# A flamingo layer on Trainium2: front from a transposed copy of x, first heads stacked within SBUF, heads in pairs, weight steps subtracted in PSUM

### What does this kernel compute?

```python
# per batch element: x (256, 512), ctx (256, 256), pos (256, 2); 32 heads of 16; I = 1408
def xattn(x, ctx, pos, Wq, Wkv, Wout, bout):
    q = x @ Wq;  k, v = split(ctx @ Wkv)            # 32 heads of 16
    q, k = rope(q, pos), rope(k, pos)
    w = softmax(q @ k.T / 4)
    return (w @ v) @ Wout + bout

def ffn(x, w_gate, w_up, w_down, up_idx, down_idx):
    # weight rows and token rows are scaled by max|row| / 448 and rounded to float8_e4m3 steps
    g = qlinear(fp8(x), fp8(w_gate))[:, down_idx]
    u = qlinear(fp8(x), fp8(w_up))[:, down_idx]
    t = silu(g) * u
    return qlinear(fp8(t), fp8(w_down))

x = x + tanh(g_xattn) * xattn(layernorm(x), ctx, pos, ...)
x = x + tanh(g_ffn)   * ffn(layernorm(x), ...)
```

### Which lines change?

- A transposed copy of x is an input of its own. The column means come from a matmul with ones, VectorE subtracts them from the transposed x, and the reciprocal deviation is multiplied into the q rotation tables; the eight f32 transposes and ScalarE's two copies go. The weights of q and k are loaded in halves, and the gathers start behind them.
- The first four heads of both stacks are filled by DMAs straight from the parts in SBUF. The other heads go through DRAM by quads (four heads), and equal terms that stand side by side are filled by one DMA. The second half's rotation and split are moved behind the first pairs' maxima.
- The loop runs over 16 pairs of heads: one maximum over 128x1024 and one exponential over 128x1024 a pair, with the logits in two banks and the transposed logits in two.
- A weight unit's step is bf16; VectorE does its scaling and floor and the sum of all units. TensorE transposes the f32 sum and subtracts the bf16 step by a second matmul with minus the identity, in PSUM; GpSimd's subtraction and floors go. `BY_POOL` is empty. The gathered rows stand in a ring of 6, and all 15 units are done by slot 17 of the loop.

```diff
-K_TERMS = (0, 2, 1, 1, 0, 0)
+K_TERMS = (2, 1, 0, 1, 0, 0)
...
-UNITS = ["gu"] * 7 + ["d"] + ["gu"] * 2 + ["d"] + ["gu"] * 2 + ["d"] * 2
+UNITS = ["gu"] * 8 + ["d"] + ["gu"] * 2 + ["d"] + ["gu"] + ["d"] * 2
...
-GU_RING = 4
+GU_RING = 6
+STEP_RING = 4
...
+MAX_AT = [-1, 1, 3, 4, 5, 6, 7, 8, 9, 10, 11, 12, 13, 14, 15]
+SUM_AT = [0, 2, 4, 5, 6, 7, 8, 9, 10, 11, 12, 13, 14, 15, 16]
+TURN_AT = [1, 3, 5, 6, 7, 8, 9, 10, 11, 12, 13, 14, 15, 16, 17]
+BY_POOL = ()
...
-LAG = 2
+LAG = 1
...
+        def direct_move(c, term, m):
+            row = term * HD + m * HALF
+            dst = stack[c][row:row + HALF, 0:QUAD].rearrange("j hh n -> j (hh n)")
+            return dst, parts[c][0:HALF * QUAD, 0, C_TERMS[c][term], m]
...
+            for part in range(PARTS):
+                move("k", part, (0, 1))
+            for part in range(PARTS):
+                move("q", part, (0,))
+            for part in range(PARTS):
+                save("k", 0, part)
+            for part in range(PARTS):
+                save("q", 0, part)
+            for quad in range(DIRECT, HALF_QUADS):
+                for c in "kq":
+                    for part in range(PARTS):
+                        fan_out(c, quad, part)
...
-                nc.gpsimd.tensor_tensor(unit_cols(u, w_q), unit_rows(u).rearrange("p w d -> p (w d)"), unit_steps(u),
-                                        ALU.subtract).then_inc(w_quant, 1)
...
+            pool.wait_ge(idx_in, 16)
+            pool.wait_ge(wq_in[1], 16)
+            gather(0)
             third_part("k", 0)
+            gather(1)
+            pool.wait_ge(stacked["q"][0], 16 * moves_of(Q_TERMS, 0))
+            for n in range(2, GU_RING - 1):
+                gather(n)
...
-                for w in range(rows.shape[1]):
-                    done = nc.scalar.activation(step[:, w * cols:(w + 1) * cols], rows[:, w, :], ACT.Abs, scale=unit_numbers(u, w_shifted)[:, w:w + 1])
+                nc.scalar.activation(unit_steps(u), flat_rows(u), ACT.Abs, scale=STEP_SHIFT).then_inc(w_abs, 1)
...
+                for w in range(factor.shape[1]):
+                    half = step[:, w * cols:(w + 1) * cols]
+                    nc.vector.tensor_scalar(half, half, factor[:, w:w + 1], STEP_FLOOR, ALU.mult, ALU.max).then_inc(w_floored, 1)
...
+            mean = ps[:, MEAN_BANK, 0:N].unsqueeze(1).broadcast_to([P, DK, N])
+            nc.vector.scalar_tensor_tensor(out=xcT[:], in0=mean, scalar=-1.0 / D, in1=xT_sb, op0=ALU.mult, op1=ALU.add).then_inc(xcT_set, 1)
...
+            nc.vector.tensor_tensor(q_tables[:], tables[:], ps[:, RSTD_BANK, 0:N].unsqueeze(1).broadcast_to([P, 2, N]), ALU.mult).then_inc(q_tables_set, 1)
...
-            for s in range(OUT_SLOT + 1):
-                inverses(s)
-                if s < H:
+            for s in range(PAIRS + LAG + 2):
+                if s < PAIRS:
                     dve.wait_ge(s_full, s + 1)
-                    if s >= QUAD:
-                        dve.wait_ge(st_full, s - QUAD + 1)
+                    if s >= 2:
+                        dve.wait_ge(st_full, s - 1)
...
+                if s == 0:
+                    rope("k", 1)
+                if s == 1:
+                    rope("q", 1)
+                if s == 2:
+                    first_rest("k", 1)
+                if s == 3:
+                    first_rest("q", 1)
...
                 for b in range(blocks):
-                    mm = nc.tensor.transpose(ps[:, turn_bank(u, n)].bitcast(BF16)[:, b * P:(b + 1) * P], q[:, (b0 + b) * P:(b0 + b + 1) * P], ident_bf[:])
+                    turned = ps[:, turn_bank(u, n), b * P:(b + 1) * P]
+                    src = slice((b0 + b) * P, (b0 + b + 1) * P)
+                    nc.tensor.matmul(turned, rows[:, src], ident[:], start=True, stop=False, is_transpose=True)
+                    mm = nc.tensor.matmul(turned, step[:, src], minus_bf[:], start=False, stop=True)
...
-            def logits(head):
+            def logits(pair):
+                if pair:
+                    pe.wait_ge(max_done, pair)
...
+                    if s == 0:
+                        pe.wait_ge(v_set, QT)
+                    if s % 2 == 0:
                         for c in "qk":
-                            pe.wait_ge(stacked[c][s // HH], 16 * TERMS)
+                            pe.wait_ge(stacked[c][s // 2], 16 * moves_of(C_TERMS[c], s // 2))
                     logits(s)
```

More of the change, by code:

```diff
@@ L116, with runs_of, moves_of @@
 WARMING, WARMING_H, WARMING_T, WARMING_TURN = 12, 14, 9, 3
+T_PIECES = [(0, 5), (5, IK - 5)]
 CHUNKS = [(lo, min(512, I - lo)) for lo in range(0, I, 512)]
-def terms_of(terms, part):
-    return [t for t, of in enumerate(terms) if of == part]
+def runs_of(terms, part):
+    runs = []
+    for t, of in enumerate(terms):
+        if of == part:
+            if runs and runs[-1][1] == t:
+                runs[-1] = (runs[-1][0], t + 1)
+            else:
+                runs.append((t, t + 1))
+    return runs
+def moves_of(terms, quad):
+    if quad < DIRECT:
+        return 2 * len(terms)
+    return sum(len(runs_of(terms, part)) for part in range(PARTS))
 def at(slots, s):
@@ L275, in flamingo_layer @@
         saved = {c: [[sem(f"{c}_saved{half}{part}") for part in range(PARTS)] for half in range(HALVES)] for c in "qk"}
-        stacked = {c: [sem(f"{c}_stacked{half}") for half in range(HALVES)] for c in "qk"}
+        stacked = {c: [sem(f"{c}_stacked{quad}") for quad in range(QUADS)] for c in "qk"}
         s_full, max_done, st_full, exp_done = sem("s_full"), sem("max_done"), sem("st_full"), sem("exp_done")
@@ L389, in load_down, with move @@
                 sp.dma_start(d_rows[n], a["w_down"][n * P:(n + 1) * P, :]).then_inc(d_in[n], 16)
-            WRITTEN = (1, 3, 4)
+            def move(c, part, ms):
+                sp.wait_ge(split[c][0], WRITTEN[part])
+                for term, of in enumerate(C_TERMS[c]):
+                    if of == part:
+                        for m in ms:
+                            dst, src = direct_move(c, term, m)
+                            sp.dma_start(dst, src).then_inc(stacked[c][0], 16)
             def save(c, half, part):
+                first = 0 if half else DIRECT
@@ L396, in save @@
                 sp.wait_ge(split[c][half], WRITTEN[part])
[L397 to L404, removed]
@@ L407, in _ @@
[L407 to L428, removed]
+                for m in range(2):
+                    dst = scratch[c][half, part, first:HALF_QUADS, m].rearrange("g j hh n -> g (j hh) n")
+                    sp.dma_start(dst, parts[c][first * HALF * QUAD:P, half, part, m]).then_inc(saved[c][half][part], 16)
@@ new lines, in fan_out @@
+            def fan_out(c, quad, part):
+                half, g = divmod(quad, HALF_QUADS)
+                sp.wait_ge(saved[c][half][part], 32)
+                src = scratch[c][half, part, g].rearrange("m j hh n -> (m j) (hh n)")
+                for lo, hi in runs_of(C_TERMS[c], part):
+                    dst = stack[c][lo * HD:hi * HD, quad * QUAD:(quad + 1) * QUAD].rearrange("d hh n -> d (hh n)")
+                    sp.dma_start(dst, src.unsqueeze(0).broadcast_to([hi - lo, HD, QUAD * N])).then_inc(stacked[c][quad], 16)
@@ new lines, in _ @@
+            sp.dma_start(wout_sb[:], a["wout"].rearrange("(k p) n -> p k n", p=P)).then_inc(wout_in, 16)
+            for c in "kq":
+                for part in range(PARTS):
+                    save(c, 1, part)
+            for quad in range(HALF_QUADS, QUADS):
+                for c in "kq":
+                    for part in range(PARTS):
+                        fan_out(c, quad, part)
+            for n, pair in enumerate(DOWN_PAIRS):
+                if n:
+                    sp.wait_ge(max_done, pair)
+                    load_down(n)
@@ L588, in _ @@
             first_part("q", 0)
             second_part("q", 0)
-            first_part("k", 1)
-            second_part("k", 1)
-            first_part("q", 1)
+            for part in range(PARTS):
+                act.wait_ge(split["q"][0], WRITTEN[part])
+                for term, of in enumerate(Q_TERMS):
+                    if of == part:
+                        dst, src = direct_move("q", term, 1)
+                        nc.scalar.dma_start(dst, src).then_inc(stacked["q"][0], 16)
+            for t in range(QT):
+                act.wait_ge(v_projected, t + 1)
+                act.wait_ge(ones_set, 2)
+                nc.scalar.copy(v_aug[:, t, :, 0:HD], ps[:, V_BANKS[t]].rearrange("p (h d) -> p h d", d=HD)).then_inc(v_set, 1)
@@ L614, in exponentials @@
+            def exponentials(pair):
+                act.wait_ge(st_full, pair + 1)
+                if pair >= QUAD:
+                    act.wait_ge(pv_done, pair // 2 - 1)
+                first = 2 * pair % (2 * QUAD)
+                nc.scalar.activation(pT[:, first:first + 2].rearrange("p h k n -> p (h k n)"), ps[:, T_BANK:T_BANK + 2].rearrange("p h n -> p (h n)"), ACT.Exp,
                                      scale=HD ** -0.5).then_inc(exp_done, 1)
```

(98 more changed lines are left out.)

462 lines of the change are left out of this document (215 added, 247 removed).

### Where does the old version spend its time?

How to read it: one execution, slowest core, us unless ns; L and a number is a source line. 1 busy time by engine, 2 the same in 40 slices (tenths; PEclk the granted TensorE clock), 3 DMA queues, 4 the chain that set the end, 5 groups by cost and what they waited for, 6 DMA issues and landing times.

```text
span 179.4 us, 3030 instructions; the slowest of 8 cores (172.4 to 179.4 us)
## 1 busy us (share of the span) xinstructions
PE 117.8 (66%) x812; PEld 78.2 (44%) x812; DVE 142.6 (79%) x264; ACT 83.1 (46%) x134; POOL 92.8 (52%) x60
## 2 busy tenths in 40 slices
PE   4428999004589425959636867669983989634792
PEld 4416883003355304726424445543432943433362
DVE  1365889602999269999995999999699999999953
ACT  0036522500866607455461856959325825655110
POOL 2085223460297716945958696485317029957500
PEclk9957999655857995586955799995799699999579
DMA  3888589797789950316305500000004600000003
GB/s 80 185 263 243 180 127 261 156 182 228 170 170 160 316 231 2 119 33 246 119 0 208 234 2 2 4 0 0 0 0 137 251 0 0 0 0 4 4 0 117
DMA packets 9706, 19.88 MB, mean 111 GB/s; under 512 B 1470, under 2 KB 4952, under 8 KB 9305
## 3 DMA queue, kind: packets, MB, share of 16 engines
q1 hardware_dynamic: 7545, 13.00, 28.1%
q0 software_dynamic: 1584, 5.77, 10.5%
q10 hardware_dynamic: 560, 0.92, 2.2%
HBM read 17.57 MB, written 2.11 MB: 110 GB/s over the span
## 4 chain that ended last, share of the span: by engine, by line
PE 23%; issue 21%; DMA 19%; DVE 17%; POOL 11%; ACT 4%; SPq 3%; DVEq 1%; POOLq 0%; ACTq 0%
POOL w_q L481 7%; DMA gu_rows<-in_w_gu,idx_sb 6%; DMA k_scratch<-pT 5%; DMA q_stack<-q_scratch 5%; PE ps L1192 4%; DMA idx_sb<-in_down_idx 4%; PE ps L1214 3%; PE ps L1025 3%; DVE negmax L814 3%; PE ps L1095 2%; DVE w_amax L698 2%; DVE gu_rows L720 2%; PE ps L1016 2%; SPq L404 2%; POOL h L489 2%
## 5 line engine op out<-in xcount | busy, mean ns | idle before, releaser
L814 DVE TENSOR_REDUCE negmax<-ps 128x2 bf16<-128x512 f32 x32 | 21.5, 681 | 11.4 <-PE ps L1067 11.4
L1067 PE MATMUL ps<-k_stack,q_stack 96*128 96x256 bf16 x64 | 15.3, 333 | 18.5 <-DMA q_stack<-q_scratch 11.8
L613 ACT ACTIVATE pT<-ps 128x512 f32<-128x512 f32 x32 | 18.9, 597 | 13.1 <-PE ps L1081 12.8
L481 POOL TENSOR_TENSOR w_q<-gu_rows,w_step 128x1024 bf16<-128x1024 f32 x7 | 17.7, 2529 | 13.1 <-DVE gu_rows L720 13.1
L1079 PE MATMUL ps<-q_stack,k_stack 96*128 96x256 bf16 x64 | 20.2, 329 | 2.3 <-ACT pT L613 2.3
L1016 PE MATMUL ps<-ident_bf,w_q 128*128 128x128 bf16 x132 | 12.0, 242 | 13.4 <-POOL w_q L481 8.1
L1081 PE MATMUL ps<-ident_bf,negmax 128*128 128x128 bf16 x128 | 20.3, 255 | 0.0
L457 POOL DMA_INDIRECT gu_rows<-in_w_gu,idx_sb x11 | 11.3, 1031 | 13.0 <-DMA idx_sb<-in_down_idx 7.2
L698 DVE TENSOR_REDUCE w_amax<-gu_rows 128x2 f32<-128x1024 f32 x11 | 13.3, 1212 | 5.1 <-DMA gu_rows<-in_w_gu,idx_sb 5.0
L1016 PEld LDWEIGHTS ps<-ident_bf,w_q 128*128 128x128 bf16 x132 | 9.3, 108 | 17.8 <-issue 17.5
L1081 PEld LDWEIGHTS ps<-ident_bf,negmax 128*128 128x128 bf16 x128 | 15.0, 117 | 3.0
(11 more groups left out here) (127 smaller groups left out, 277.9 us busy)
## 6 DMA issues: line engine op xcount, KB each, us to landing
k_stack<-k_scratch SPq DMA_DIRECT2D x12, 128.0 KB, 3.8
q_stack<-q_scratch SPq DMA_DIRECT2D x12, 128.0 KB, 7.0
d_rows<-in_w_down SPq DMA_DIRECT2D x2, 704.0 KB
rope_space<-in_w_down SPq DMA_DIRECT2D x2, 704.0 KB, 4.7
wq_sb<-in_wq SPq DMA_DIRECT2D x1, 1024.0 KB
wout_sb<-in_wout SPq DMA_DIRECT2D x1, 1024.0 KB, 12.9
k_scratch<-pT SPq DMA_DIRECT2D x6, 128.0 KB, 6.1
q_scratch<-pT SPq DMA_DIRECT2D x6, 128.0 KB, 3.5
```

Source lines behind the costliest of these rows:

```text
L481: nc.gpsimd.tensor_tensor(unit_cols(u, w_q), unit_rows(u).rearrange("p w d -> p (w d)"), unit_steps(u), ALU.subtract).then_inc(w_quant, 1)
L613: nc.scalar.activation(pT[:, head % (2 * QUAD)], ps[:, T_BANK + head % 2].rearrange("p (k n) -> p k n", n=N), ACT.Exp, scale=HD ** -0.5).t ...
L814: nc.vector.tensor_reduce(negmax[:, s % QUAD], ps[:, S_BANK + s % 2].rearrange("p (t n) -> p t n", n=N), AX.X, ALU.max, negate=True).then_ ...
L1067: mm = nc.tensor.matmul(ps[:, S_BANK + head % 2, t * N:(t + 1) * N], stack["q"][0:ROWS, head, t * P:(t + 1) * P], stack["k"][0:ROWS, head, ...
```

### What were the times without the change?

| | before |
|---|---|
| time, median of 3 runs | 180.44 us (180.13 to 180.57) |
| profiled execution: span of the slowest core | 179.4 us (cores: 172.4 to 179.4 us) |
| PE busy | 117.8 us (66%), 812 matmuls |
| DVE busy | 142.6 us (79%), 264 instructions |
| ACT busy | 83.1 us (46%) |
| POOL busy | 92.8 us (52%) |
| chain that ended last, by engine | PE 23%, issue 21%, DMA 19%, DVE 17%, POOL 11%, ACT 4% |
| DVE busy in 30 to 40 us, in 80 to 90 us | 4.34 us, 10.00 us of 10 |

### What happened to the run time?

The edit cost 9.9% of the run time.

The changed kernel took 197.21 us (median of 4 runs, 196.26 to 197.88); the kernel before took 180.28 us beside it (179.11 to 180.57). The ratio is 1.0987, with a 95% interval of 1.0906 to 1.1068. The time lies outside the predicted range and on the other side of no change.

The account below looks back on a forecast made before the run. Bound by a front where engines run dry, waiting for stacks through DRAM, then by VectorE in the loop. From 180.4 us, 5 by the second residual, 3 in the tail and some for less contention gave 171 us, range 161 to 179.

Parts of the forecast that it names:

- The stages that bound: Up to the second residual: engines run dry until first logits at 42.90 us, then mostly VectorE limits the loop until 134.44.
- 83 us for 16 slots: Loop over head pairs: VectorE needs about 4.9 us a slot, so sixteen slots with waits take about 83 us.
- The first quad filled within SBUF: Front: no DRAM write and read, a quarter of the bytes before the first pair; helps first logits come 13 us sooner.
- The start of the loop: Front: tables about 5 us sooner and first quad filled within SBUF; first logits near 29.5 us, about 13 us sooner.
- The stretch behind the loop: Loop's end near 118 us to second residual near 129.5: output projection takes 11 to 12 us instead of 19.
- The tail: The tail of 45 us loses the last units' sums and copies, about 3 us.
- Less contention: Whole kernel: some more time off beyond the 5 and 3 us, 1.4 us in the sum, with no row cited.
- The rival: TensorE sets the loop: Loop: 132 added f32 transposes make slots 6.5 us, loop ends near 140, kernel 190 us; chance of slower 0.06.

### Why was the prediction wrong?

**The main cause.** The change kept SyncE's queue busy four times as long with filling the q and k stacks, and the loop over the heads ran dry behind it. The queue spent 18 us on issuing the stacks' 36 DMAs before and 78 us on 98 of them after, with no pause of more than half a microsecond from 29 to 102 us. The stacks of the fifth head came at 56.5 us and those of the seventeenth at 94.2 us, and VectorE stood idle 9.9 and 9.0 us in front of those pairs. In front of the seventeenth head the queue reached the last save at 81.2 us, and the landings of that save and of the fan-out behind it took 5.6 and 7.0 us more. With the q stack's writes to DRAM and reads from it issued by GpSimd instead, and nothing taken away, the kernel took 179.6 us instead of 197.2 us (beside a kernel before of 178.95 and 180.28 us).

| start on the slowest core of the profiled execution, us | first maximum | last maximum | second residual | span |
|---|---|---|---|---|
| before | 43.60 | 118.8 | 133.78 | 179.4 |
| after | 37.58 | 132.57 | 150.78 | 196.0 |
| after, first quad through DRAM | 41.91 | 128.36 | 144.32 | 186.4 |
| after, no wait for later stacks | 36.26 | 125.47 | 143.88 | 185.8 |
| after, later stacks not made at all | 41.54 | 117.94 | 133.89 | 175.8 |
| after, q's DMAs on GpSimd's queue | 39.77 | 119.49 | 135.44 | 179.0 |

Of the 17.0 us between the changed kernel's span and that of the last row, 15.3 lie between the first and the last maximum (95.0 against 79.7 us). Outside the gaps the changed kernel's loop was not slow: its last six intervals between maxima took 31.05 us, VectorE busy 30.04, at a granted clock of TensorE of 0.81; with q's DMAs on GpSimd's queue they took 31.05 us too, at 1.00. The kernel before needed 75.2 us for its loop, so even the loop without the long gaps, which now holds more of the weight work and the second half's rotation, is no shorter than the old one.

**Point by point.**

- *The stages that bound (right in part).* The prediction saw that the first logits waited for stacks through DRAM, and it made VectorE set the loop. That pace came out: in the run with q's DMAs on GpSimd's queue the last seven intervals between maxima took 36.1 us, 5.2 us each, which is the forecast of 83 us for 16 slots. In the changed kernel itself two waits for the queue, 18.9 us together, came on top, and the prediction had no such term.
- *"The first quad filled within SBUF" as a pure gain (the step that failed).* The prediction's sum charged the DMAs that fill the stacks (moves within SBUF, saves to DRAM, fan-outs back) nothing, though the change turns 36 of them into 104 and the sync queue issues 98 one after another; what they held of that queue grew by 60 us. Seven of the eight quads still go through DRAM, now behind 18 moves. Most moves and saves held the queue for 0.6 to 0.75 us, and some saves far longer, up to 6.90 us. With the first quad sent through DRAM too, the kernel took 188.6 us (ratio 1.0405 instead of 1.0987): the loop began 4.3 us later, and its fifth and seventeenth heads came 2.5 and 4.1 us sooner.
- *The start of the loop (mis-sized).* Forecast were first logits at 29.5 us; they came at 36.8 us, and at 35.5 to 40.9 us in the variants. The tables did come 6 us sooner, but they were no longer what q waited for. The transposed x landed at 12 us, and q's projection stood in TensorE's program behind a matmul of the deviations that waited 4.9 us for a chain of small VectorE operations. Its 16 matmuls took 5.7 us, q's rotation began 4.3 us later than before (25.8 against 21.5), and issuing the moves took until 34.5 us.
- *The stretch behind the loop (near, at the higher clock).* The forecast put the loop's end, one slot of 5 us behind the last maximum, at 118 and the residual at 129.5 us, which makes some 16 us from the last maximum to the residual. It was 18.2 us at a granted clock of 0.81 and 16.0 us at 1.00 (2.4 GHz), against 15.0 us before. Not all 15 weight units stood inside the loop: the last ones' sums and transposes share this stretch with the output projection, and TensorE is busy 14.6 of the 16.0 us even at 1.00.
- *The tail (mis-sized).* The last units' sums and copies were to give back about 3 us. From the second residual to the end it took 45.6 us before, 45.2 us in the changed kernel at a granted clock of 0.75, and 41.9 to 43.6 us in the variants, at 0.88 to 1.00.
- *"Less contention" (no row for it).* The forecast took off another 1.4 us under this name, and no run shows it by itself. A weight sum over 128x512 on VectorE took 0.745 us, where 0.65 was forecast.
- *The rival: TensorE sets the loop (not borne out).* Its price of 190 us was near the measured one, but for another reason. What the change adds is 132 bf16 matmuls that subtract, while 132 transposes turn from bf16 to f32. Leaving out the subtracting matmuls gave 192.7 us with the queue in the way. Out of its way it moved the time from 178.4 to 178.0 us and the last six intervals between maxima not at all (31.05 us both).
- *What is left of the gain.* Even with the later stacks not made at all the kernel took 178.4 us, level with the kernel before (ratio 0.9999). So a free queue alone does not lead to the predicted 171 us. From the first logits to the second residual 100 us were forecast; it was 114.0 us in the changed kernel and 96.8 us with q's DMAs on GpSimd's queue, but 90.9 us before. With the queue relieved, then, the loop and the projection came out better than forecast, and what was missing was the start, 38.7 us there instead of 29.5, and some 2 us of the tail.

**An intermediate reading that also failed.** After the first trace the waits for the stacks were taken for all of the loss. With only these waits taken away, the DMAs still issued, the kernel took 189.1 us (ratio 1.0418), not 178: it then waited 4.8 us for the output weights and 8.6 us for the down rows, which were issued at 64 and 104 us on the same queue. Removing one wait on a full queue shows the next one.

The Trainium skill, "Perfetto Trace Analysis", section "What 'DMA-bound' means", counts among the DMA-bound kernels those in which the issuing engine's sequencer track is solid with DMA slices, and its section "DMA Optimizations" says that balancing over the engines that can issue may help then. The trace agrees: issue rows with no pause over half a microsecond from 29 to 102 us, and 17.6 us less (9.7% of the kernel before, by the ratios) once GpSimd took q's. The Trainium skill, "DMA: Bandwidth & Descriptors", section "Issuing engines are not separate DMA queues", says that issuing from several engines saves only sequencer time, "which is usually small relative to the DMA itself". For one DMA the trace agrees: the second half's last save held the queue for 0.7 us and landed 5.6 us after its start. In sum it was not small here: 98 DMAs of 16 to 96 KB held the queue for 78 us of a 196 us span, and the measurement decides.

**What stays open.** Why six saves of k took 13.7 us in the second half and 4.5 us in the first is not shown. They stood right behind the 1 MB load of the output weights in the changed kernel and in all variants that issued them (13.7 to 16.4 us), that load was 13.5 us in landing, and no run moved it. The time to issue, the order on the queue and the wait of transfers behind others were not told apart either, since moving q's DMAs changed all three; a variant with the same bytes in fewer saves has no measured time. The mean granted clock of the slowest core was 0.75 in the changed kernel and 0.86 to 0.93 in the runs that relieved the queue or its waits. The clock alone is not the cause: the four cores of the changed kernel that had 0.85 to 0.88 still took 187.7 to 190.7 us in the profiled execution, against 173.6 to 177.6 us at 0.86 to 0.89 with the later stacks and the subtracting matmuls left out. The other four, at 0.74 to 0.76, took 192.5 to 196.0 us. Why the clock differs between cores and runs is open.

### What carries over to other kernels?

Before splitting transfers to start work sooner, count the DMAs that each queue has to issue and multiply by what one takes in its rows, then lay that sum beside the time at which each later consumer needs its data. A transfer that one consumer gets 4.3 us sooner can delay every later one of the same queue; here the kernel with its first quad filled early took 8.6 us more than the one without, of which a part may be the clock's. When a wait for a DMA is found, look at the issuing queue before the transfer: if its rows have no pause, giving some of them to an idle engine is a small edit; a third of them, 33 of 98, was worth 17.6 us here.

### What did the runs show that was not expected?

- A DMA's hold on the sync queue did not follow its bytes: it was 0.38 us for some saves of 128 KB before, 0.60 to 0.73 us for most saves of 48 to 64 KB and for moves of 16 KB after, and 1.1 to 6.9 us for single saves in between.
- A matmul of 128x128 that subtracts in PSUM, 132 times, added 29.0 us to TensorE's busy time by its spans and 0.5 us to the kernel by the medians (0.7% by the ratios) once the queue was out of the way, though the clock was lower in the run without it.
- The sum over 128x512 took 0.745 us, where it had a mean of 1.138 us. Two things had changed, GpSimd's work beside it and the step's type (bf16), and no run told them apart. With GpSimd issuing q's DMAs beside it, its median was still 0.744 us.
